# Reordering the first layer's step and moving one gated product from GpSimd to VectorE in a two-layer Mamba2 kernel

### Which function is being tuned?

```python
xn = _layernorm(x)
x = x + mixer0(xn) + tree(xn)       # layer L0
xn = _layernorm(x)
x = x + mamba2_1(xn) + moe(xn)      # layer L1

def mixer0(x):                      # L0's mixer and its MLP
    x = x + mamba2_0(rmsnorm(x, norm1_w))          # 8 heads of 64, state 16, 3 taps
    return x + silu(rmsnorm(x, norm2_w) @ mlp_w1 + mlp_b1) @ mlp_w2 + mlp_b2
def tree(x):                        # 256 leaf probabilities: products of 255 sigmoid gates
    return (leaf_prob(sigmoid(x @ Wq.T @ routers.T)) @ leaf_values) @ Wout_w.T + Wout_b
def mamba2(u):                      # L1: 4 heads of 128, state 64, 4 taps
    z, xBC, dt = split(u @ in_proj)
    x, B, C = split(silu(causal_conv(xBC)))
    dt = softplus(dt + dt_bias)
    state = state * exp(dt * A) + dt * x * B       # scanned over the sequence
    y = state . C + D * x
    return rmsnorm(y * silu(z)) @ out_proj
def moe(x):                         # 8 experts, each takes its 1024 best rows
    G, idx = top_k(softmax(x @ Wr).T, 1024)
    return scatter_add(idx, G * (gelu(x[idx] @ W1 + b1) @ W2 + b2))
```

### What does the change do?

In L0 the four early up-projections come ahead of the leaves' transposes and their copies, on TensorE, on ScalarE and in the order of the banks. VectorE adds the back's first residual before the last chunk is mixed and before the next rows are normed (xn), and it reads the raw dt (dt_raw) right after the residuals and not after the next rows (xo). ScalarE's exponential for dt comes before the copies of block 0. The split up-weights are made inside the call of step0 in which the first back runs, ahead of its low parts, the rest of L1's weights after the loop, and TensorE waits for the split weights just before the first up-projection. In L1 the product of y with its gate goes from GpSimd to VectorE, after the update of the state.

```diff
@@ -51,7 +51,7 @@
 
 
 W_FIRST, W_REST = 17, 15
-PREPPED_FIRST, PREPPED = 21, 34
+PREPPED_FIRST, PREPPED_UP, PREPPED = 21, 29, 34
 
 
 EARLY_UPS, LATE_UPS = (0, 1, 2, 3), ((4,), (5,), (6,), (7,))
@@ -133,7 +133,8 @@
 
         self.lag = 1 if tree else 2
 
-        self.back = (["h2T0", "h2T1", "lT0", "lT1"] + [f"up{k}" for k in range(HB)]
+        self.back = (["h2T0", "h2T1"] + [f"up{k}" for k in EARLY_UPS] + ["lT0", "lT1"]
+                     + [f"up{k}" for k in range(len(EARLY_UPS), HB)]
                      + [f"down{c}" for c in range(CH)] + ["nT0", "nT1", "rt0", "rt1"]) if tree else []
 
 
@@ -929,13 +930,6 @@
                 g.tensor_tensor(Xs[:, q, :].rearrange("p (h e) -> p h e", h=NH1), x3,
                                 WEND[:, hd].unsqueeze(2).to_broadcast([P, NH1, P]), ALU.mult).then_inc(s1.xs.sem, 1)
 
-            def gated1(i, c):
-
-                q = c % 2
-                s1.y0.wait_ge(pool, i, c + 1)
-                s1.zs.wait_ge(pool, i, c + 1)
-                g.tensor_tensor(yb[:, q, :], yb[:, q, :], zs[:, q, :], ALU.mult).then_inc(s1.yg.sem, 1)
-
             def y_rms1(i, c):
                 s1.ssq.wait_ge(pool, i, c + 1)
                 s1.x2.wait_ge(pool, i, c - 3)
@@ -974,7 +968,6 @@
             for n in range(TILES1):
                 if n + 1 < TILES1:
                     xrows1(*divmod(n + 1, CH))
-                gated1(*divmod(n, CH))
                 if n:
                     y_rms1(*divmod(n - 1, CH))
                 if n + 2 == TILES1:
@@ -1134,13 +1127,13 @@
                     conv_silu(L, s, f, 0)
                     conv_silu(L, s, f, 1)
                     gates(L, s, f)
-                if b is not None:
-                    lT_copies()
                 for j in EARLY_UPS:
                     if f is not None and j < 3:
                         conv_silu(L, s, f, j + 2)
                     if b is not None:
                         up(b, j)
+                if b is not None:
+                    lT_copies()
                 if f is not None:
                     chunk(L, s, f, 0)
                 for c in range(CH):
@@ -1160,8 +1153,8 @@
                         square2(f, c)
                 if n is not None:
                     rows_turned(L, s, n)
+                    dt_exp(L, s, n)
                     raw(L, s, n, 0)
-                    dt_exp(L, s, n)
                 if b is not None:
                     for k in range(2):
                         p = back_wait(act, b, f"nT{k}")
@@ -1174,8 +1167,8 @@
                     a.activation(sx[:, 1, :, :], sx[:, 0, :, :], ACT.Exp).then_inc(sme_sig.sem, 1)
 
             rows_turned(LAYERS[0], sets[0], 0)
+            dt_exp(LAYERS[0], sets[0], 0)
             raw(LAYERS[0], sets[0], 0, 0)
-            dt_exp(LAYERS[0], sets[0], 0)
             step0(0, None, 1)
             act.wait_ge(w_rest, 16 * W_REST)
             a.activation(W[1]["A"][:, :], W[1]["A"][:, :], ACT.Exp).then_inc(a_exp, 1)
@@ -1411,6 +1404,9 @@
                                                scalar=n2w[:, k:k + 1], in1=W1H[k][a], op0=ALU.mult,
                                                op1=ALU.subtract).then_inc(prepped, 1)
                         count += 1
+                assert count == PREPPED_UP, count
+
+            def rest_of_mixer():
                 dve.wait_ge(a_exp, 2)
                 mixer_weights(LAYERS[1], W[1])
                 assert count == PREPPED, count
@@ -1537,7 +1533,6 @@
 
             def dt_steps(L, s, i):
                 dvedt.begin(i)
-                dt_raw(L, s, i)
                 dt_ratio(L, s, i, dvedt)
                 softplus(L, s, i, dvedt)
                 dvedt.end()
@@ -1633,6 +1628,8 @@
                     for j in range(4):
                         conv(L, s, f, j, dve0)
                         keep_halo(L, s, f, j)
+                if isinstance(b, int) and b == 0:
+                    rest_of_weights()
                 if b is not None:
                     h2T_low()
                 if f is not None:
@@ -1656,29 +1653,38 @@
                         norm(n)
                 if f is not None:
                     dve0.end()
-                def last_mixed():
+                def residual(c):
+                    if c == 0:
+                        xb_sig.wait_ge(dve, b, CH)
+                    p = back_wait(dve, b, f"down{c}")
+                    v.tensor_tensor(xb[:, c, :], p[:, 0:D], xb[:, c, :], ALU.add).then_inc(x1_sig.sem, 1)
+                    x1_sig.wait_ge(dve, b, c + 1)
+                    dveb.put(v.bn_stats(nst[:, 0:6], xb[:, c, :]))
+                    dveb.see(dve)
+                    xo_sig.wait_ge(dve, b, c - 3)
+                    apart(dve)
+                    dveb.put(v.bn_aggr(nmv[:, c, :], nst[:, 0:6]))
+                    dveb.see(dve)
+                    nrs_sig.wait_ge(dve, b, c - 3)
+                    v.tensor_scalar(nve[:, c:c + 1], nmv[:, c, 1:2], 1e-5, None,
+                                    ALU.add).then_inc(nve_sig.sem, 1)
+
+                def first_residual():
+                    if b is not None:
+                        residual(0)
                     if f is not None:
                         mixed0(s, f, CH - 1)
 
                 if n is not None:
-                    layer_norm(L, s, n, last_mixed)
+                    layer_norm(L, s, n, first_residual)
                 else:
-                    last_mixed()
+                    first_residual()
                 if b is not None:
-                    xb_sig.wait_ge(dve, b, CH)
-                    for c in range(CH):
-                        p = back_wait(dve, b, f"down{c}")
-                        v.tensor_tensor(xb[:, c, :], p[:, 0:D], xb[:, c, :], ALU.add).then_inc(x1_sig.sem, 1)
-                        x1_sig.wait_ge(dve, b, c + 1)
-                        dveb.put(v.bn_stats(nst[:, 0:6], xb[:, c, :]))
-                        dveb.see(dve)
-                        xo_sig.wait_ge(dve, b, c - 3)
-                        apart(dve)
-                        dveb.put(v.bn_aggr(nmv[:, c, :], nst[:, 0:6]))
-                        dveb.see(dve)
-                        nrs_sig.wait_ge(dve, b, c - 3)
-                        v.tensor_scalar(nve[:, c:c + 1], nmv[:, c, 1:2], 1e-5, None,
-                                        ALU.add).then_inc(nve_sig.sem, 1)
+                    for c in range(1, CH):
+                        residual(c)
+                if n is not None:
+                    dt_raw(L, s, n)
+                if b is not None:
                     back_wait(dve, b, "h2T1")
                     for c in range(CH):
                         nrs_sig.wait_ge(dve, b, c + 1)
@@ -1716,13 +1722,14 @@
             dve.wait_ge(own, 2)
             norm(0)
             layer_norm(LAYERS[0], sets[0], 0)
+            dt_raw(LAYERS[0], sets[0], 0)
             dt_steps(LAYERS[0], sets[0], 0)
             step0(1, 0, None)
-            rest_of_weights()
             step0(2, 1, 0)
             with dve.Fori(2, STEPS - 1) as i:
                 step0(i + 1, i, i - 1)
             step0(None, STEPS - 1, STEPS - 2)
+            rest_of_mixer()
             step0(None, None, STEPS - 1)
             dve.drain().then_inc(phase, 1)
             dve.wait_ge(phase, 5)
@@ -1900,6 +1907,12 @@
                 e3 = E[:, q, 0:512].rearrange("p (h t) -> p h t", h=NH1)
                 v.tensor_tensor(e3, e3, GP.unsqueeze(1).to_broadcast([P, NH1, P]), ALU.mult).then_inc(s1.M.sem, 1)
 
+            def gated1(i, c):
+                q = c % 2
+                s1.y0.wait_ge(dve, i, c + 1)
+                s1.zs.wait_ge(dve, i, c + 1)
+                v.tensor_tensor(yb[:, q, :], yb[:, q, :], zs[:, q, :], ALU.mult).then_inc(s1.yg.sem, 1)
+
             def sums1(i, c):
                 q, n = c % 2, CH * i + c
                 s1.t1.wait_ge(dve, i, c + 1)
@@ -1911,11 +1924,13 @@
                 s1.intra_full.wait_ge(dve, i, c + 1)
                 v.tensor_tensor(yb[:, q, :], yb[:, q, :], INTRA[:, :], ALU.add).then_inc(s1.y0.sem, 1)
                 if n + 1 == CH * STEPS:
+                    gated1(i, c)
                     return
                 p = front1(dve, "state", n)
                 s1.S.wait_ge(dve, i, c)
                 if (n + 1) % (CH * STEPS // NB) == 0:
                     v.memset(S[:, :], 0.0).then_inc(s1.S.sem, 1)
+                    gated1(i, c)
                     return
                 for k in range(NH1):
                     sl = slice(P * k, P * (k + 1))
@@ -2218,9 +2234,11 @@
                 if f is not None:
                     gates(L, s, f)
                 if b is not None:
-                    turned(b, "lT", leaf, leaf_sig, 1)
+                    if isinstance(b, int) and b == 0:
+                        pe.wait_ge(prepped, PREPPED_UP)
                     for j in EARLY_UPS:
                         up(b, j)
+                    turned(b, "lT", leaf, leaf_sig, 1)
                 if f is not None:
                     chunk(L, s, f, 0)
```

(1 more changed line is left out.)

### What does the profiler show before the change?

One profiled execution on the slowest core, in us unless ns is written; L12 is line 12 of the kernel. 1 busy time (PEld: TensorE's weight loads), 2 busy tenths in 40 slices (PEclk: granted clock), 3 DMA queues, 4 the chain that ended last, 5 costly groups with the idle time before them and its releaser, 6 DMA issues.

```text
span 1686.7 us, 22664 instructions
## 1 busy us (share of the span) xinstructions
PE 1504.6 (89%) x7315; PEld 1092.8 (65%) x7315; DVE 1081.1 (64%) x2557; ACT 725.6 (43%) x1468; POOL 534.1 (32%) x631
## 2 busy tenths in 40 slices
PE   3869989898998989989878888899989999999996
PEld 2546766666566666767644555555457988888885
DVE  3876658574675847566258888888865565465542
ACT  0325252242424224152235555565645565555552
POOL 1232414233140432314212323232241454343352
PEclk8879989899898989989877999999999999999998
DMA  6101020200202011020131111111102443333332
GB/s 201 51 13 63 1 89 25 86 27 26 87 0 88 25 51 62 0 89 13 38 127 55 60 38 59 63 64 63 47 27 73 98 101 72 93 65 83 93 52 25
DMA packets 71846, 100.90 MB, mean 60 GB/s; under 512 B 13000, under 2 KB 58192, under 8 KB 71760
## 3 DMA queue, kind: packets, MB, share of 16 engines
q1 hardware_dynamic: 59472, 82.77, 15.1%
q0 software_dynamic: 12288, 17.05, 6.0%
HBM read 74.30 MB, written 25.49 MB: 59 GB/s over the span
## 4 chain that ended last, share of the span: by engine, by line
PE 65%; issue 15%; POOL 7%; DVE 6%; ACT 5%; DMA 1%; another core or an unknown queue 1%; SPq 0%; PEldq 0%; POOLq 0%; ACTq 0%; DVEq 0%; PEld 0%
PE bank L2061 61%; POOL yb L937 2%; POOL Xs L929 2%; POOL ry L945 1%; PE bank L2171 1%; PE bank L2139 1%; PE bank L2427 1%; POOL out L993 1%; ACT tg L1071 1%; ACT L1023 1%; POOL ry L942 0%; DVE xn L1535 0%; PE bank L2115 0%; SPq L585 0%
## 5 line engine op out<-in xcount | busy, mean ns | idle before, releaser
L2016 DVE TENSOR_TENSOR aml<-m0big,amh 128x512 fp32r<-128x512 f32 x128 | 88.1, 689 | 162.8 <-ACT amh L1326 153.3
L993 POOL DMA_INDIRECT out<-EW,IDX x64 | 105.7, 1652 | 228.7 <-DVE EW L2001 214.1
L1321 ACT ACTIVATE m0big<-bank,eb 128x512 f32<-128x512 f32 x128 | 87.9, 687 | 147.5 <-PE bank L2061 126.3
L2061 PE MATMUL bank<-w2h,amh 128*128 128x256 f32 x512 | 147.9, 289 | 0.0
L2061 PE MATMUL bank<-w2l,amh 128*128 128x256 f32 x512 | 144.9, 283 | 0.0
L2061 PE MATMUL bank<-w2h,aml 128*128 128x256 f32 x512 | 144.7, 283 | 0.0
L2061 PE MATMUL bank<-EW,am 128*128 128x256 f32 x512 | 126.4, 404 | 0.0
L2061 PEld LDWEIGHTS bank<-EW,am 128*128 128x128 f32 x512 | 105.3, 206 | 17.2 <-ACT am L1110 0.3
L1110 ACT ACTIVATE am<-bank,b 128x512 f32<-128x512 f32 x64 | 44.0, 687 | 157.1 <-PE bank L2061 157.1
L2061 PE MATMUL bank<-xTh,w1h 128*128 128x512 f32 x256 | 103.7, 405 | 4.8 <-DVE w1l L2007 2.8
L2061 PEld LDWEIGHTS bank<-w2h,amh 128*128 128x128 f32 x512 | 97.6, 191 | 8.5 <-issue 5.8
(11 more groups left out here) (336 smaller groups left out, 3732.0 us busy)
## 6 DMA issues: line engine op xcount, KB each, us to landing
EW<-in_e_w SPq DMA_DIRECT2D x16, 1024.0 KB, 5.9
dA0b<-dA_d SPq DMA_DIRECT2D x16, 512.0 KB, 3.7
E<-dA_d SPq DMA_DIRECT2D x16, 512.0 KB, 5.5
m0big<-dA_d SPq DMA_DIRECT2D x16, 512.0 KB, 4.7
xin<-in_L_attn_x SPq DMA_DIRECT2D x8, 512.0 KB
xp<-in_L_attn_x SPq DMA_DIRECT2D x8, 512.0 KB, 3.8
rows_d<-xo SPq DMA_DIRECT2D x8, 512.0 KB, 3.0
x_d<-xb SPq DMA_DIRECT2D x8, 512.0 KB, 4.0
```

The costliest lines, as they stand in the source:

```text
L993: g.indirect_dma_start(out=out_rows, out_offset=bass.IndirectOffsetOnAxis(ap=IDX[:, 4 * u + c:4 * u + c + 1], axis=0), in_=ye[:, q, c, :], ...
L1321: a.activation(am2[:, j % 2, :], bank[j % 2][:, :], ACT.Gelu, bias=eb1[:, u // 2, j:j + 1]).then_inc(gelu_sig.sem, 1)
L2016: v.tensor_tensor(aml[:, j % 4, :], am2[:, j % 2, :], amh[:, j % 4, :], ALU.subtract).then_inc(am_low.sem, 1)
L2061: return t.matmul(out_, lhsT, rhs, start=first, stop=last)
```

### What were the times without the change?

| | |
|---|---|
| median of 3 runs | 1685.98 us (1681.75 to 1687.04) |
| profiled execution | 1688.65 us, span 1686.7 us |
| TensorE busy over the span | 1504.6 us (89%) |
| VectorE busy | 1081.1 us (64%) |
| ScalarE busy | 725.6 us (43%) |
| GpSimd busy | 534.1 us (32%) |
| 350 to 430 us (L0): TensorE / VectorE busy of 80 us, granted clock | 72.40 / 53.55, 0.94 |
| 1000 to 1050 us (L1's mixer): TensorE / VectorE busy of 50 us, granted clock | 44.66 / 43.91, 0.97 |

### What did the forecast say?

L0 was taken as bound by TensorE, busy about nine tenths of a steady step. Savings of 48 us over seven steps plus 7 for the weights made 55, less about 10 reappearing: 1686 less 45, 1641 us, range 1622 to 1664.

### What happened to the run time?

Change in run time: -4.4%.

The kernel after takes 1610.69 us (median of 4 runs, 1607.46 to 1614.67) against 1685.88 us for the kernel before: a ratio of 0.9559 (95% interval 0.9529 to 0.959), 75.2 us less. The profiled execution of after has a span of 1611.4 us.

What follows compares the result with a forecast made beforehand.

Steps and rivals of the forecast that it cites:

- TensorE's wait for VectorE's residual: L0: the first residual now precedes the last mixed rows and normed rows, so 3.3 us per step should go.
- its wait for ScalarE's copy of the leaves: L0: the four up-projections no longer stand behind the leaves' copy, saving 2.2 us per step.
- the copy of the next rows: L0: dt's exponential leaves its place between projection and next rows' copies; half of 2.6 us, 1.3, saved per step.
- waits that come back: L0: about 10 us reappear; next rows stand behind the dt projection on VectorE, an up-projection may wait for its bank.
- the earlier dt chain: L0: the dt chain starts earlier, which may shorten its waits; left out of the sum.
- the warning of the forecast: L0: an up-projection may wait for its bank, part of the 10 us for waits that reappear.
- The single wait of 12.5 us for the weights: L0: five mixer operations and TensorE's head start save perhaps 7 us; the up-projection still waits for eight weight operations.
- L1 at no net change: L1: the multiply adds 21.6 us to VectorE, but its final sum's waits of 16.3 us need not remain.
- The last sum's wait of 16.3 us: L1: VectorE waits in twelve places because the preceding chunk's reciprocal root stands behind GpSimd's multiply; now it need not.
- The case for slower: L0's reordered waits all return at the next buffer, VectorE's 21.6 us fall wholly on L1's path: 1708 us; chance 0.03.

### Why the forecast had the direction right and the size too small

The forecast was 1641 us with a range from 1622 to 1664; the kernel took 1610.69 us. Faster was right; the gain was 75.2 us and not 45.

**The main cause.** In L0 TensorE sets the time, and most of its waits of 2 to 3 us cost their own length and then a stretch at the half clock behind them. In a step of before, TensorE stood idle for 3.1 us and then worked for 5.7 us at a granted clock of 0.50. With the waits of the old kernel merely filled with 22 useless matmuls a step, and no dependence changed, the kernel took 1653.0 us, 36 us less than before. A step then ran at a clock of 1.00 and took 94.4 us, about 9 of it useless, where it had taken about 100.6. The change removes or shortens the waits themselves: over six steps of L0, TensorE's idle time falls by 35.8 us, and the same 2443 matmuls take 31.1 us less at a clock of 0.98 instead of 0.92. These 66.9 us are most of the 75.2.

**The step that failed: a wait was priced at its own length.** The sum took 3.3 us a step for TensorE's wait for VectorE's residual, 2.2 for its wait for ScalarE's copy of the leaves and 1.3 for the copy of the next rows, 6.8 in all or 48 over seven steps, less 10 for waits that come back, and had no term for the clock. As a count of waits it was near: 38 us against the 35.8 of idle time that went, although the residual's and the next rows' waits stood in full in six steps and not in seven. The missing term is the 31.1 us of busy time. It is about the 30 us by which 1641 missed.

**Term by term.** With the first residual alone put back behind the normed rows, the kernel took 1645.74 us, 35 us more than the kernel after. Its six steps were 5.9 us longer each where 3.3 were forecast: 3.2 of idle time and 2.8 of busy time.

With the dt work alone put back, it took 1638.56 us, 28 us more. About 10 us of that were lost ahead of the six steps, and 3.3 in each of them where 1.3 were forecast: the 2.6 us wait for the next rows' copy returned, one for the decays joined it, and some 7 us at or near the half clock followed. The forecast named the earlier dt chain and left it out; it belonged in the sum.

With the leaves alone put back ahead of the up-projections, it took 1613.91 us: 3 us in all, where 2.2 a step, 15 us, were forecast. There the warning of the forecast held, that an up-projection may wait for its bank: the kernel after has 5.3 us of such waits, and 2.4 of the leaves' transposes for theirs.

**The single wait of 12.5 us for the weights** was priced at 7 us, and the start of L0 did come out 9.5 us shorter (the six steps begin at 115.40 us and not at 124.88), but not for that reason; here the sum was lucky. With the old making of the weights put back, the wait returned with 10.5 us and the six steps still began at 115.39 us. With the dt work alone put back they began at 125.14, so these 9.5 us hang on the dt work. The kernel after waits 4.6 us for the decays where the old one waited for the weights, and 2.7 us in the next step for the low parts of the split rows. A smaller gain from the weights is not excluded: with only the residual or only the leaves put back, the six steps began at 110.54 and 111.80 us.

**L1 at no net change** was nearly right, and its mechanism half so. The last sum's wait of 16.3 us, which the forecast laid to the root behind GpSimd's multiply, did vanish when the multiply left GpSimd, and came back with it. The profile names no releaser for it, so that it was the root is argued and not shown. But VectorE got 32 products of 0.676 us, 21.6 us, and other waits grew: in L1's mixer its busy time rose by 14.2 us, as its other work took some 7 us less, and its idle time fell by only 8.8. The mixer is 5.4 us longer than before, and 7 us longer than with the product back on GpSimd (364.4 against 357.6 us). The rest of the profile, from ScalarE's last read into yb to the end, takes 422.5 to 423.7 us in the four profiled kernels with the product on VectorE and 424.8 to 428.0 in the four with it on GpSimd, which gives some of that back; what causes it was not tried. The kernel with the product on GpSimd and the weights made as before took 1610.43 us, so the two parts together are worth nothing that was measured.

**The case for slower** (1708 us, with L0's waits all back at the next buffer and VectorE's 21.6 us in full on L1's path) didn't come: TensorE's waits in the later steps of L0 come to 19.9 us against 55.1, and they are short, of 1.1 us or less in all but two places.

### What carries over to other kernels?

When TensorE sets the time and its granted clock over a stage is below full, price a wait by what follows it too: read the granted clock in fine stretches behind the wait, and count about half of the time at the half clock as lost. Read it in more than one step, since the same wait was followed by the full clock in some steps here and by the half clock in others. Filling such waits with harmless matmuls tells how much of the time is the clock's before any order is changed. Then put the parts of a reordering back one at a time, since a wait that goes can leave its time to the next one on the same buffers.

### What did the runs show of the hardware that was not expected?

Adding work made the kernel faster: 22 useless matmuls in each step of L0 took it from 1688.8 us (the kernel before beside it on the same chip) to 1653.0 us, as the granted clock of a step went from 0.90 to 0.95 up to 1.00. The amount decided: with 45 matmuls a step the clock was full too, and the kernel took 1710.39 us (1684.56 for the kernel before beside it).

The same wait did not always bring the clock down: behind the leaves' wait of 2.2 us in the kernel before, it stayed at 1.00 in three of six steps and fell in the other three.

The waits of 1.1 us and less that the change left behind are followed by little at the half clock: 3.6 us at 0.54 in a step of 88.9 us, where in a step of before there were 5.7 us behind the residual's wait alone and 8.1 us behind the one for the next rows' copies:

```profile
522.30:530.40 8.10, 8.02 (x27) 0.50 0.26 73
```
